# Two layer norms of a fused window-attention and convolution block: banks waited for one at a time, and work of the neighbouring stages inside the norms

## The diff under test

Each norm's operations become functions of the norm and the group, and are called in a new order.

- A spread waits, step by step, for the scaling that last read its own bank, no longer for all scalings of the group before. Each norm has a list of the bank of every step; the first norm's last steps use banks 0 to 4 too, so that banks 6 and 7 are left to k and q.
- First norm: the bias products stand behind the first centring, the weight folding behind the first variance, and centring of group 3 stands ahead of spreading group 1. q and k of step 0 stand behind the spread of step 13, those of step 1 behind the last spread. ScalarE no longer waits for all 16 scalings before it writes q and k out.
- Second norm: the centring of group 0 is ahead of the last step's denominators, group 1's centring and group 0's variance ahead of its projection, and ScalarE squares group 0 ahead of the last logarithm. The first two fc1 products stand ahead of the last group's spread.
- The first norm's buffers lie behind q and k in the arena, as q and k are now written during the norm.

The core of the diff (renamings, and the same code taken out of the old nest, are left out):

```diff
+        SCALE_BANKS = ((5, 6, 7, 5, 6, 7, 5, 6, 7, 0, 1, 2, 3, 4, 5, 3), (5, 6, 7, 5, 6, 7, 5, 6, 7, 5, 6, 7, 5, 6, 7, 4))
...
-                def spread(g):
-
-                    pe.wait_ge(s["rstd"], g + 1)
-                    if g:
-                        pe.wait_ge(s["scaled"], LN_GROUP * g)
-                    for u in range(LN_GROUP):
-                        if u == 3:
-                            pe.wait_ge(s["scaled"], LN_GROUP * g + 1)
...
+            def spread(n, g, steps=range(LN_GROUP)):
+
+                s, banks = ln_sems[n], SCALE_BANKS[n]
+                pe.wait_ge(s["rstd"], g + 1)
+                for u in steps:
+                    j = LN_GROUP * g + u
+                    if banks[j] in banks[:j]:
+                        pe.wait_ge(s["scaled"], max(k for k in range(j) if banks[k] == banks[j]) + 1)
+                    elif banks[j] < LN_GROUP:
+                        pe.wait_ge(s["squared"], 2 * LN_GROUPS)
+                    elif banks[j] == LN_GROUP:
+                        pe.wait_ge(s["logvar"], LN_GROUPS)
+                    ins = slice(Q * u, Q * (u + 1))
+                    nc.tensor.matmul(psum[:, banks[j], 0:STEPC], E("spread")[ins, :], ln_rs[n][g % 2][ins, :],
+                                     start=True, stop=True).then_inc(s["spread"], 1)
...
             pe.wait_ge(ln_consts_loaded, 16)
-            layer_norm(ln_sems[0], x_ready, fold_first_norm)
-
+            pe.wait_ge(x_first_loaded, 16)
+            centre(0, 0)
+            pe.wait_ge(early_loaded, 16)
+            shifted_biases()
+            pe.wait_ge(x_loaded, 16)
+            centre(0, 1)
+            variance(0, 0)
+            folded_weights()
+            pe.wait_ge(x_rest_loaded, 16)
+            centre(0, 2)
+            pe.wait_ge(vb_taken, 1)
+            pe.wait_ge(weights_folded, 1)
+            spread(0, 0)
+            variance(0, 1)
+            centre(0, 3)
+            spread(0, 1)
+            variance(0, 2)
+            spread(0, 2, range(1))
+            variance(0, 3)
+            spread(0, 2, range(1, LN_GROUP))
...
-            pe.wait_ge(ln_sems[0]["scaled"], STEPS - 1)
-            for s in range(2):
-                pe.wait_ge(xw_ready, s + 1)
-                if s:
-                    pe.wait_ge(qk_ready, QK + 1)
-                q_project(s)
-                k_project(s)
+            spread(0, 3, range(2))
+            pe.wait_ge(xw_ready, 1)
+            pe.wait_ge(ln_sems[0]["scaled"], 9)
+            q_project(0)
+            k_project(0)
+            spread(0, 3, range(2, LN_GROUP))
+            pe.wait_ge(xw_ready, 2)
+            pe.wait_ge(qk_ready, QK + 1)
+            q_project(1)
+            k_project(1)
...
+            pe.wait_ge(x1_ready, STEPS - 2)
+            centre(1, 0)
             spread_denominators(STEPS - 1)
+            centre(1, 1)
+            variance(1, 0)
             project(STEPS - 1)
-
-
+            centre(1, 2)
+            variance(1, 1)
+            pe.wait_ge(x1_ready, STEPS)
             pe.wait_ge(fc1_folded, 3)
-            layer_norm(ln_sems[1], x1_step, bank_5_free)
+            spread(1, 0)
+            centre(1, 3)
+            variance(1, 2)
+            spread(1, 1)
+            variance(1, 3)
+            spread(1, 2)
...
+            pe.wait_ge(ln_sems[1]["squared"], 2 * LN_GROUPS)
+            pe.wait_ge(ln_sems[1]["scaled"], 1)
+            fc1(0)
+            fc1(1)
+            spread(1, 3)
             pe.wait_ge(ln_sems[1]["scaled"], STEPS)
-            for k in range(RING):
-                fc1(k)
+            fc1(2)
...
+                if g >= 2:
+                    act.wait_ge(s["spread"], LN_GROUP * (g - 1))
...
-            act.wait_ge(ln_sems[0]["scaled"], STEPS)
...
+            square(1, 0)
             log_denominators(STEPS - 1)
             inverse_denominators(STEPS - 1)
-
-            layer_norm(ln_sems[1])
+            all_but_first_square(1)
```

More of the change, by code:

```diff
@@ L146, in build @@
         k_hd = [at_part(NW * HEADS * NTOK).rearrange("p (w h m) -> p w h m", w=NW, h=HEADS) for _ in range(2)]
+        keys_end = at_part.at
         probs_t = [at_part(UC) for _ in range(2)]
@@ L153, in build @@
         LN_GROUPS = STEPS // LN_GROUP
[L154 to L157, removed]
+        ln_sq, ln_lv, ln_rs = [], [], []
+        for behind in (keys_end, xw_end):
+            ln_part = Carve(arena, arena_cols)
+            ln_part(behind)
+            ln_sq.append([ln_part(LN_GROUP * STEPC).rearrange("p (u n) -> p u n", u=LN_GROUP) for _ in range(2)])
+            ln_lv.append([ln_part(STEPC) for _ in range(2)])
+            ln_rs.append([ln_part(STEPC) for _ in range(2)])
+        SCALE_BANKS = ((5, 6, 7, 5, 6, 7, 5, 6, 7, 0, 1, 2, 3, 4, 5, 3), (5, 6, 7, 5, 6, 7, 5, 6, 7, 5, 6, 7, 5, 6, 7, 4))
         mlp_part = Carve(arena, arena_cols)
@@ L324, in _ @@
         def _(pe):
-            def layer_norm(s, ready, fold):
-                def centre(g):
-                    ready(g)
-                    if g:
-                        pe.wait_ge(s["squared"], 2 * g)
-                    for u in range(LN_GROUP):
[L333 to L348, removed]
-                def spread(g):
-                    pe.wait_ge(s["rstd"], g + 1)
-                    if g:
-                        pe.wait_ge(s["scaled"], LN_GROUP * g)
-                    for u in range(LN_GROUP):
-                        if u == 3:
-                            pe.wait_ge(s["scaled"], LN_GROUP * g + 1)
[L358 to L386, removed]
-                    for i in range(IMGS):
[L388 to L403, removed]
-            pe.wait_ge(ln_consts_loaded, 16)
-            layer_norm(ln_sems[0], x_ready, fold_first_norm)
+            def centre(n, g):
+                s = ln_sems[n]
+                if g:
+                    pe.wait_ge(s["squared"], 2 * g)
+                for u in range(LN_GROUP):
+                    cols = slice((LN_GROUP * g + u) * STEPC, (LN_GROUP * g + u + 1) * STEPC)
+                    for i in range(IMGS):
+                        ins = slice(Q * i, Q * (i + 1))
+                        at = Q * ((i + u) % IMGS)
+                        mm = nc.tensor.matmul(psum[at:at + Q, u, 0:STEPC], E("center")[ins, ins], x[ins, cols], start=True, stop=True)
+                mm.then_inc(s["centred"], 1)
@@ new lines, in variance @@
+            def variance(n, g):
+                s = ln_sems[n]
+                pe.wait_ge(s["squared"], 2 * (g + 1))
+                if g:
+                    pe.wait_ge(s["logvar"], g)
+                for u in range(LN_GROUP):
+                    mm = nc.tensor.matmul(psum[Q * u:Q * (u + 1), LN_GROUP, 0:STEPC], E("mean", u, LN_GROUP), ln_sq[n][g % 2][:, u, :],
+                                          start=True, stop=True)
+                mm.then_inc(s["var"], 1)
+            def spread(n, g, steps=range(LN_GROUP)):
[12 more added lines that the diff above has]
+                                     start=True, stop=True).then_inc(s["spread"], 1)
@@ new lines, in shifted_biases, with folded_weights @@
+            def shifted_biases():
+                for col, name in enumerate(("wq", "wk")):
+                    nc.tensor.matmul(psum[:, 7, col:col + 1], E(name), E("n1b"), start=True, stop=True)
+                for i in range(IMGS):
+                    mm = nc.tensor.matmul(psum[Q * i:Q * i + C, 7, 2:3], E("wv")[:, C * i:C * (i + 1)], E("n1b"), start=True, stop=True)
+                mm.then_inc(bias_mm, 1)
+            def folded_weights():
+                pe.wait_ge(biases_folded, 7)
+                nc.tensor.matmul(psum[:, 7, 0:P], E("vb"), E("wproj"), start=True, stop=True).then_inc(vb_mm, 1)
+                pe.wait_ge(gains_folded, 1)
+                nc.tensor.matmul(psum[:, 6, 0:WEIGHTS], E("center"), weights, start=True, stop=True).then_inc(center_mm, 1)
@@ L881, in _, with square, inverse_std, all_but_first_square @@
         def _(act):
[L882 to L896, removed]
+            def square(n, g):
+                s = ln_sems[n]
+                act.wait_ge(s["centred"], g + 1)
+                for half in range(2):
+                    pair = slice(2 * half, 2 * half + 2)
+                    nc.scalar.activation(ln_sq[n][g % 2][:, pair, :], psum[:, pair, 0:STEPC], ACT.Square).then_inc(s["squared"], 1)
+            def inverse_std(n, g):
+                s = ln_sems[n]
+                act.wait_ge(s["var"], g + 1)
+                nc.scalar.activation(ln_lv[n][g % 2], psum[:, LN_GROUP, 0:STEPC], ACT.Ln, bias=E("eps")).then_inc(s["logvar"], 1)
+                act.wait_ge(s["logvar"], g + 1)
+                if g >= 2:
+                    act.wait_ge(s["spread"], LN_GROUP * (g - 1))
+                nc.scalar.activation(ln_rs[n][g % 2], ln_lv[n][g % 2], ACT.Exp, scale=-0.5).then_inc(s["rstd"], 1)
+            def all_but_first_square(n):
                 for g in range(LN_GROUPS):
                     if g < LN_GROUPS - 1:
-                        square(g + 1)
-                    inverse_std(g)
```

(17 more changed lines are left out.)

## What the kernel has to compute

```python
def _layernorm(x, g, b):
    mu = jnp.mean(x, axis=-1, keepdims=True)
    var = jnp.mean(jnp.square(x - mu), axis=-1, keepdims=True)
    return (x - mu) * jax.lax.rsqrt(var + EPS) * g + b
...
xn = _layernorm(xt, norm1_g, norm1_b)
...
qkv = (xw @ qkv_w + qkv_b).reshape(Bw, N, 3, HEADS, dh).transpose(2, 0, 3, 1, 4)
q, k, v = (qkv[0], qkv[1], qkv[2])
attn = jnp.einsum('bhnd,bhmd->bhnm', q, k) * dh ** (-0.5)
attn = jax.nn.softmax(attn + bias, axis=-1)
out = jnp.einsum('bhnm,bhmd->bhnd', attn, v).transpose(0, 2, 1, 3).reshape(Bw, N, C)
out = out @ proj_w + proj_b
...
x = x + xr
xn = _layernorm(xt, norm2_g, norm2_b)
h = jax.nn.gelu(xn @ fc1_w + fc1_b, approximate=False)
h = h @ fc2_w + fc2_b
return x + h.transpose(0, 2, 1).reshape(B, C, H, W)
```

## The kernel as it stood

| | |
|---|---|
| median of 3 runs | 449.12 us |
| the profiled execution | 445.29 us, its span 443.5 us |
| TensorE busy | 397.8 us (90% of the span) |
| VectorE busy | 261.0 us (59%) |
| ScalarE busy | 232.9 us (53%) |
| GpSimd busy | 122.5 us (28%) |
| mean granted TensorE clock | 0.927 of full |

### Its profile

One profiled execution on the slowest core, in us unless ns is written; L12 is line 12 of the kernel. 1 busy time (PEld: TensorE's weight loads), 2 busy tenths in 40 slices (PEclk: granted clock), 3 DMA queues, 4 the chain that ended last, 5 costly groups with the idle time before them and its releaser, 6 DMA issues. The chain is left out here.

```text
span 443.5 us, 16382 instructions
## 1 busy us (share of the span) xinstructions
PE 397.8 (90%) x7406; PEld 236.3 (53%) x7406; DVE 261.0 (59%) x500; ACT 232.9 (53%) x397; POOL 122.5 (28%) x106
## 2 busy tenths in 40 slices
PE   2877999999999999999997679999999999988980
PEld 0223666666766767776664122235568466445540
DVE  0352777778777777777882251464426999113534
ACT  2525477776667677777654545981524433450100
POOL 3201443445445444444341000001000916100000
PEclk9886999999999999999999985995659999999996
DMA  8400000000000000000000000000000000000214
GB/s 328 212 0 1 1 4 3 1 3 3 4 3 3 3 1 3 3 4 2 3 3 1 1 1 0 2 2 0 1 1 4 4 3 4 3 4 3 69 45 112
DMA packets 1512, 9.46 MB, mean 21 GB/s; under 512 B 288, under 2 KB 416, under 8 KB 1184
## 3 DMA queue, kind: packets, MB, share of 16 engines
q1 hardware_dynamic: 1440, 8.38, 5.6%
HBM read 5.97 MB, written 2.41 MB: 19 GB/s over the span
## 5 line engine op out<-in xcount | busy, mean ns | idle before, releaser
L1474 POOL TENSOR_TENSOR arena<-arena 128x588 f32<-128x588 f32 x64 | 75.1, 1174 | 124.1 <-DVE arena L1200 124.1
L694 PE MATMUL psum<-xn_h,dwork 32*32 32x392 f32 x2016 | 62.0, 512 | 1.1 <-ACT xn_h L1062 0.7
L1198 DVE TENSOR_TENSOR arena<-psum,early 128x588 f32<-128x588 f32 x64 | 49.1, 767 | 21.6 <-PE psum L440 20.6
L924 ACT ACTIVATE arena<-arena 128x588 f32<-128x588 f32 x64 | 44.5, 695 | 32.2 <-POOL arena L1474 32.2
L931 ACT ACTIVATE arena<-psum 98x588 f32<-98x588 f32 x64 | 41.9, 655 | 28.6 <-PE psum L451 28.6
L451 PE MATMUL psum<-early,arena 128*98 128x128 f32 x384 | 55.0, 279 | 2.0 <-ACT arena L931 1.9
L1200 DVE TENSOR_REDUCE arena<-arena 128x12 f32<-128x588 f32 x64 | 49.0, 766 | 2.2
L440 PE MATMUL psum<-arena 64*49 64x147 f32 x1024 | 46.2, 295 | 2.4 <-DVE arena L1198 2.4
L694 PEld LDWEIGHTS psum<-xn_h,dwork 32*32 32x32 f32 x2016 | 37.6, 104 | 19.9 <-issue 8.9
L451 PEld LDWEIGHTS psum<-early,arena 128*98 128x98 f32 x384 | 39.2, 127 | 16.1 <-issue 13.1
L440 PEld LDWEIGHTS psum<-arena 64*49 64x49 f32 x1024 | 27.8, 120 | 22.5 <-issue 17.5
(11 more groups left out here) (150 smaller groups left out, 580.2 us busy)
## 6 DMA issues: line engine op xcount, KB each, us to landing
out<-x SPq DMA_DIRECT2D x16, 147.0 KB
late<-late_in SPq DMA_DIRECT2D x1, 1836.5 KB, 14.5
x<-x_in SPq DMA_DIRECT2D x2, 784.0 KB, 6.0
x<-x_in SPq DMA_DIRECT2D x1, 1568.0 KB, 10.8
early<-early_in SPq DMA_DIRECT2D x1, 666.0 KB, 6.1
early<-early_in SPq DMA_DIRECT2D x1, 192.5 KB, 2.5
```

The costliest lines, as they stand in the source:

```text
L694: mm = nc.tensor.matmul(psum[Q * c:Q * (c + 1), 4 + 2 * (quarter % 2) + quarter // 2, 0:CC], diag[number % 2][rows, Q * j:Q * (j + 1)], h1 ...
L924: nc.scalar.activation(score[p], score[p], ACT.Exp).then_inc(p_ready, 1)
L1198: nc.vector.tensor_tensor(score[p].rearrange("p (b n) -> p b n", b=2), psum[:, 0:2, 0:UC // 2], rel, ALU.add).then_inc(s_biased, 1)
L1474: nc.gpsimd.tensor_tensor(v, v, top, ALU.subtract).then_inc(s_shifted, 1)
```

## Timing with the edit

The changed kernel takes 431.09 us (median of 10 runs, 427.37 to 434.75). The kernel before, run beside it, takes 446.11 us (median of 10, 444.8 to 453.73). The profiled execution after took 429.69 us (span 427.9), that of before 445.29 us (span 443.5).

The account below looks back on a forecast made before the run. The prediction took the norms to be bound by chains of short waits between TensorE, ScalarE and VectorE, with no engine full: 449.1 - 5 (first norm) - 10 (second norm) + 1 (added waits) = 435 us, range 429 to 442.

Parts of the forecast that it names:

- Work moves into waits: Both norms: no engine is full, each is a chain of short waits; the change removes no work but moves it into them.
- The early start of the second norm: Second norm: first centring runs ahead of the last denominators, so the first scaling moves from 252.43 to about 247 us.
- The second norm as a whole: Second norm up to the MLP: first fc2 product at about 261 us instead of 271.46, so 10 us saved.
- The first norm: First norm: first spread some 3 us earlier, first q product about 27 us instead of 32.32; scores follow, 5 us saved.
- The allowance of 1 us for added waits: TensorE, which runs in order: added waits take 1 us off the gain.
- No gain of the clock: Clock, 0.61 in the 10 us from 260: fewer gaps may lift it or the MLP may get the low level; counted nothing.
- The feared other side: Denser MLP and attention: clock stays low some 30 us, products take twice their time, giving back all 14 us, to 452.
- Waiting for single banks: First norm: spreads wait for one bank rather than all four scalings; no size of its own.

## Review

### Why the prediction was right, and which of its steps were off

The main cause of the 15 us is the new order around the second norm. As a mark for the end of attention serves the bias product, a small product of TensorE for the bias of fc1, ahead of the last step's denominators and projection. The distance from it to the first fc2 product shrank from 32.92 to 21.89 us, 11.0 of the 15.6 us by which the span shrank; a part of it is the clock that came with the order, as said below. With the second norm changed alone it was 21.88 us and the kernel took 0.9746 of the time before; with the first norm changed alone it stayed at 32.15 us and the ratio was 0.9858.

- **The time.** 435 us was forecast, with a range of 429 to 442; 431.09 us was measured. The forecast gain of 14 us was 15.0 between the medians and 15.8 by the ratio (446.11 x 0.0354). The direction and the size held, in part by luck: the sum began at 449.1 us, the median of three runs, where ten runs gave 446.11, and its terms missed in both directions (below).
- **Work moves into waits.** The forecast said that no engine is full in the norms and that their cost is a chain of waits. It held: the work and VectorE's durations are the same (its fours still take 2.15 us), and what shrank is the idle time ahead of them, 8.25 to 2.15 us at the first scaling of the second norm.
- **The early start of the second norm, forecast as 5.4 us** (first scaling from 252.43 to 247 us). It measured 5.16 us from the bias product on. With the first centring and squaring of this norm put back behind the last denominators and the projection, the first scaling came 6.46 us later and the first fc2 product 6.45 us later, some 1.3 us of which I put to a lower clock in that trace. The kernel took 434.89 us. Some 1.4 of the 5.16 us are the clock's too, by an estimate: the last projection and the first centring took 1.68 and 1.61 us before, and 0.93 and 0.94 after.
- **The second norm as a whole, forecast as 10 us.** It measured 11.0: 5.16 at the start, 2.39 between the first and the last scaling, and 3.48 between the last scaling and the first fc2 product. A part of the last two is the clock's, for which the forecast counted nothing: before, it was at 0.50 from 263 us on, and in the changed kernel at 1.00.
- **The first norm, forecast as 5 us: mis-sized.** It measured 3.2 us at the first scores (40.18 to 36.94). Two of its terms were too large. The first spread came 1.74 us earlier and not 3, since the centring of the third group now stands ahead of it and the two products of the weight folding took 0.80 and 1.23 us instead of 0.49 and 0.76. The first q product came at 30.45 us and not at 27: I had taken the spreads and variances at their durations at the full clock, but the clock stood at 0.50 from 25 to 30 us, where one spread took 1.67 us and a variance 1.53.
- **The allowance of 1 us for added waits** cost nothing that can be seen: the last projection does come later (5.05 us behind the bias product instead of 3.36), but VectorE had added it to x by 241.74 us, and the first spread of the second norm, at 242.93, had waited for other work. **No gain of the clock** was counted. The clock did give something: at the head of the MLP it was 1.00 after and 0.50 from 265 to 275 us before, and behind the first fc2 product the changed kernel is 1.19 us shorter. These terms and the second norm's made up for the first norm's: the span shrank by 15.6 us where 14 were forecast.
- **The feared other side**, a low clock on the denser attention and MLP for 30 us, did not come in any trace; a low stretch behind the MLP is there before (0.58 to 0.74 from 295 to 325 us) and after (0.50 to 0.69 from 285 to 315). A low stretch of 10 us at the head of the MLP did come when the first two fc1 products were put behind the norm. With 3.28 us more ahead of the first fc2 product and 4.90 more behind it in the trace, the kernel took 436.49 us.
- **Waiting for single banks** carried little that the times can show. The forecast listed it among the causes without a figure of its own. With a wait for all scalings of the groups before put back ahead of every group of spreads, the kernel took 432.88 us (430.2 to 439.83), which can't be told from 431.09. In the trace, taken from the longest of its runs, it costs 0.9 us up to the last scaling of the second norm and 1.8 us at the first q product; with a low clock behind both, the first scores came 3.17 us later and the first fc2 product 2.25 us.

What stays open is why the clock stays up at the head of the MLP. That it fell, with the first two fc1 products behind the norm, because TensorE had too little to do at the end of the norm was my theory, and the theory fell. With these two products behind the norm, and copies of them that nobody waits for left inside it, TensorE's work was the same as in the changed kernel up to the last scaling, but the clock still fell to 0.50 at about 255 us, and the kernel took 436.23 us. So I can't divide the 3.3 us that the early fc1 pair gives ahead of the first fc2 product between the GELUs that run earlier and the clock. The clock's share there is at most some 2.2 us, by an estimate from the two traces: 20 products of fc1 took 4.79 us at the low clock, and at the 1.56 us that 12 took in the changed kernel they would take 2.6.

### What to carry to other kernels

Where one stage's tail is a chain of small dependent operations, start the next stage's first operations ahead of it in program order, on each in-order engine of the chain; here a squaring of 1.5 us ahead of the last logarithm paid for itself more than twice. To find such a place, measure the distance between two marks that bound the stage in both traces, and look for the wait that VectorE or ScalarE has ahead of its first instruction: that, and not the small bubbles between its later groups, was the largest term. Take durations from stretches at the clock that the stage will have, and not from the stretch beside it.

### What the runs showed of the hardware that was not expected

**GpSimd's copies held up VectorE.** With the weight folding of the first norm moved ahead, two tiny VectorE operations now run beside GpSimd's constant copies. VectorE and GpSimd in the timeline of the kernel after:

```profile
9.85 1.96 DVE L1186 SCALAR_TENSOR_TENSOR early<-early,small 128x1 f32<-128x1 f32 x2
11.72 0.21 DVE L1187 SCALAR_TENSOR_TENSOR early<-early,small 128x3 f32<-128x3 f32 x1
```

```profile
9.74 1.05 POOL L1477 COPY arena<-early 128x1024 f32<-128x1024 f32 x1
10.74 1.05 POOL L1478 COPY arena<-early 128x1024 f32<-128x1024 f32 x1
```

The two took 0.97 and 1.07 us for one column, and each ended with a copy; before, behind the copies, they took 0.21 to 0.22 us. The next one, at 11.72 us, is back at 0.21. The two together took 1.95 or 1.96 us in the traces of all six kernels that fold early, and 0.35 us in both that fold late, one of which is the changed kernel with only its first norm and folding put back. The Trainium skill, "GPSIMD Engine Reference", section Specifications, says that GpSimd shares its SBUF interfaces with VectorE and contends with VectorE instructions that have two SBUF inputs. The trace agrees: these operations have two, while the four just ahead of them, which read PSUM and SBUF beside the same copies, took 0.14 to 0.17 us. It probably costs little here: the folding's first product started at 12.67 us, when the variance ahead of it on TensorE was done (11.21 us, 1.54 long), and VectorE had finished at 12.25. It was not tried what a move of the copies would bring.

**Equal work, another clock.** Up to the last scaling TensorE's rows of the changed kernel and of the one that does its first two fc1 products twice, uncounted inside the norm and counted behind it, match to 0.1 us when both are counted from the bias product (the gap ahead of the next fc1 product is 1.20 us in one and 1.19 in the other), yet the clock stayed at 1.00 in one and went to 0.50 in the other, for 10 us. One run of the kernel before took 451.4 us at a mean clock of 0.911, and another 444.93 us at 0.931: a difference of 1.5% with nothing changed.

The Trainium skill, "TensorE: Matmul & The Clock Gate", Part 1, says that the number of products at the lower clock varies from run to run of one kernel with the phase of the gate; no run here shows what sets that phase.
